# One transformer block on eight cores: maxima tiles and expert pieces in pairs, y read in one copy, the last projections in more banks

## The chip, the cores and the metric

The kernel runs on the 8 cores of one Trainium2 chip. Each core computes 512 of the 4096 tokens (two batches of 2048, four cores each) and nothing is exchanged between cores. The metric is the device time in microseconds of the slowest core, as a median of runs.

## What is computed

```python
xn = layernorm(x)                       # x: (2, 2048, 128)
# attention, 16 heads of width 8
q = heads(xn @ q_w.T + q_b) / sqrt(8);  k = heads(xn @ k_w.T + k_b);  v = heads(xn @ v_w.T + v_b)
attn = softmax(q @ k.T) @ v;            a = merge(attn) @ out_w.T + out_b
# experts: softmax gate over 8, top 2; gate of e is count(e in top 2) * (sum of the two values)
for e in range(8):
    inter = xn @ wi.T + bi + (xn @ lora_A[e].T) @ lora_B[e].T        # 512 wide
    f += gate[e] * (relu(inter) @ wo.T + bo)
return x + a + f
```

Only two experts differ from zero for a token, and count times the sum of the values is the same for both. So the kernel forms two hidden layers per token (slot 0 and slot 1), adds them, multiplies by `wo` once, and scales the result by the sum of the two values, `vs`.

## The kernel before

**Tiling.** A core holds the queries of its 512 tokens and all 2048 keys. q and k are split into three bf16 parts each; six products of parts stand as 48 rows of `qM` and `kM`, so a score is one bf16 matmul. Three further rows of `qM` hold the row maximum (in three bf16 parts), which the matmul subtracts.

**Maxima.** Ahead of the scores of a head, its row maxima are found: 8 maxima tiles per head, each 128 queries by 1024 keys (two matmuls, one for each half of the array's rows), in one of two PSUM pairs of banks `psM[:, m % 2]`. DVE reduces each (line 570). `max_scores(m)` waits until the tile two before it is reduced (line 834). Pool's `cut(h)` joins the maxima and splits them in three parts, PE's `visit(h)` transposes them into a bank, ACT's `read_rows(h)` copies them out, and Pool's `send_rows(h)` issues two small DMAs that put them into `qM`. The scores of head h wait for these (line 888).

**Scores and products.** The loop over t (`NSTEP` = 128 steps, 8 to a head) issues the maxima tile 16 steps ahead, the two score tiles of the step (keys 2t, 2t+1) in a ring of three banks `psE`, and the products with v of two steps before (`PV_LAG`). ACT takes the exponential of each score tile (line 714). Products start at t = 3, with those of two steps at once, behind the reading of y (line 905), since both use the bank `psO`. With `t >= TAIL` (114) the banks of the maxima join the ring.

**Experts.** The hidden layer is cut into four chunks f. `base(f)` multiplies by `wi`, `low_rank(n)` adds the part of chunk and slot `ORDER[n]`, ACT applies the ReLU (line 688), Pool's `hidden(f)` adds the two slots, `second(f)` multiplies by `wo` and accumulates y in `psO`. These fp32 pieces are written into the order of PE by the list `EXPERTS`: ahead of the loop, 16 maxima tiles and 16 pieces alternate one by one (lines 876 to 882); `second(3)` comes in the loop at t = 1 (line 931). ACT's `read_y` (lines 692 to 698) scales y by `vs` in four instructions, one per token tile; Pool adds it to the residual in `y_tok` (line 462). ACT's order is a fixed list: its ReLUs, with `read_rows(0)` behind the fifth (`ROWS_BEHIND`), then per step two exponentials, with `read_y` behind those of t = 1.

**The end.** Behind the last products ACT saves `psO` in two halves, PE projects four token tiles, for the even and the odd head of the last pair (lines 952 and 955), DVE forms the reciprocals and combines the even part (606, 609), ACT scales the odd part (728), Pool adds both (477), and two DMAs store the result. Even projections use two banks, odd ones two; the third and fourth tile wait until the first and second are read (lines 951 and 954).

Each engine runs its own list in order, with semaphores between them; SP issues all large DMAs.

## Time and profile before

| | |
|---|---|
| runs, median (lowest to highest) | 204.26 us (204.16 to 204.94) |
| profiled execution, device time | 204.11 us |
| its span, slowest core (all cores) | 202.3 us (201.5 to 202.3) |
| PE busy | 191.7 us, 95% |
| DVE busy | 173.3 us, 86% |
| ACT busy | 163.4 us, 81% |
| POOL busy | 87.3 us, 43% |
| chain that ended last | PE 82%, DMA 5%, SPq 3%, ACT 2%, DVE 2%, POOL 2% |

Times in the rows below are microseconds from the start of the span of the slowest core. A timeline row gives start, length, engine, line of the kernel, operation, what it writes and reads, how many such instructions are merged, and in brackets the idle time of the engine before it and what ended that. L12 is line 12 of the kernel. PE is the matmul engine, DVE the vector engine, ACT the scalar engine, POOL the general engine, SP the one that issues DMAs. Busy times of PE are modelled, since matmuls overlap; the start times are the better measure.

### The profile page before, as it was taken

The numbers are of one execution on the slowest core, as the hardware profiler recorded it, in microseconds if no ns is written. First come the engines' busy times: TensorE is split into PE (matmuls) and PEld (weight loads), VectorE is DVE, ScalarE is ACT, GpSimd is POOL, SyncE is SP. The second block draws the span as 40 slices with busy tenths as digits, with TensorE's granted clock in tenths as the row PEclk, the third lists the DMA queues.
The fourth block names the chain that finished last, engine by engine and source line by source line (L and its number), as shares of the span: only waits on it lengthen the run. The fifth ranks groups of instructions, "written<-read, shape, count | busy, mean of one in ns | idle before, by whom it ended". The sixth has DMA issues, their size and how long they took to land.

```text
span 202.2 us, 4881 instructions; the slowest of 8 cores (201.5 to 202.3 us)
## 1 busy us (share of the span) xinstructions
PE 191.7 (95%) x1762; PEld 74.8 (37%) x1763; DVE 173.3 (86%) x222; ACT 163.4 (81%) x328; POOL 87.3 (43%) x230
## 2 busy tenths in 40 slices
PE   6798989999899999999999999999999999999992
PEld 6664832255233333233332333333333333332361
DVE  4668679979799999999999999999999999955432
ACT  3177633335899999999999999999999999999962
POOL 1650294658643455328343732633283346322003
PEclk9999999999999999999999999999999999999999
DMA  6922449970030404132240000000000000000001
GB/s 134 280 75 49 102 129 295 291 197 17 2 102 20 117 5 112 40 101 56 78 98 24 14 5 2 1 18 3 3 5 14 1 1 16 1 0 18 2 3 52
DMA packets 12780, 12.56 MB, mean 62 GB/s; under 512 B 2484, under 2 KB 11668, under 8 KB 12756
## 3 DMA queue, kind: packets, MB, share of 16 engines
q1 hardware_dynamic: 11588, 12.01, 22.2%
q8 instruction: 14, 0.23, 0.5%
q0 software_dynamic: 1024, 0.11, 0.4%
q10 hardware_dynamic: 144, 0.13, 0.2%
q14 instruction: 10, 0.08, 0.1%
HBM read 7.29 MB, written 4.19 MB: 57 GB/s over the span
## 4 chain that ended last, share of the span: by engine, by line
PE 82%; DMA 5%; SPq 3%; ACT 2%; DVE 2%; POOL 2%; issue 2%; POOLq 0%; ACTq 0%; DVEq 0%
PE psO L913 34%; PE psM L837 19%; PE psE L893 15%; PE psE L862 3%; DMA x<-in_x 3%; SPq L298 2%; PE psO L869 2%; PE psE L771 2%; DMA qM<-m_rows 1%; DMA kM<-k_slots 1%; ACT probs L714 1%; PE psO L862 1%; PE psM L761 1%; POOL qM L449 1%; PE psM L921 1%
## 5 line engine op out<-in xcount | busy, mean ns | idle before, releaser
L570 DVE TENSOR_REDUCE pmax<-psM 128x1 f32<-128x1024 f32 x128 | 147.5, 1216 | 5.2 <-PE psM L837 5.1
L714 ACT ACTIVATE probs<-psE 128x512 f32<-128x512 f32 x244 | 130.1, 600 | 4.1 <-PE psE L893 1.3
L913 PE MATMUL psO<-probs,v_aug 128*30 128x256 f32 x1024 | 81.2, 390 | 0.7 <-ACT x L705 0.3
L893 PE MATMUL psE<-qM,kM 51*128 51x512 bf16 x244 | 51.5, 379 | 1.2 <-ACT probs L714 1.1
L837 PE MATMUL psM<-kM,qM 48*128 48x512 bf16 x256 | 49.9, 386 | 0.9 <-DMA kM<-k_slots 0.9
L449 POOL DMA_DIRECT2D qM<-m_rows x32 | 18.8, 586 | 48.2 <-ACT m_rows L681 48.2
L913 PEld LDWEIGHTS psO<-probs,v_aug 128*30 128x30 f32 x1024 | 20.2, 106 | 35.3 <-issue 27.2
L837 PEld LDWEIGHTS psM<-kM,qM 48*128 48x128 bf16 x256 | 12.3, 92 | 52.5 <-issue 44.5
L893 PEld LDWEIGHTS psE<-qM,kM 51*128 51x128 bf16 x244 | 21.7, 94 | 16.0 <-ACT probs L714 9.8
L411 POOL TENSOR_SCALAR rowmax<-pmax 128x1 f32<-128x1 f32 x64 | 17.5, 280 | 20.4 <-DVE pmax L570 19.5
L688 ACT ACTIVATE hs<-psE,w_ffn 128x512 f32<-128x512 f32 x6 | 4.0, 686 | 7.7 <-PE psE L862 4.7
L441 POOL TENSOR_TENSOR sums<-x 30x256 f32<-30x256 f32 x12 | 8.7, 725 | 0.9
L477 POOL TENSOR_TENSOR xn<-xn 128x128 f32<-128x128 f32 x4 | 1.8, 454 | 13.8 <-ACT xn L728 13.8
L426 POOL TENSOR_TENSOR hT<-hs 128x512 f32<-128x512 f32 x4 | 5.1, 1271 | 5.3 <-ACT hs L688 5.3
L778 PE MATMUL psO<-ident 128*128 128x128 f32 x36 | 5.8, 338 | 1.6 <-POOL ident L368 1.6
L714 ACT ACTIVATE probs<-psM 128x512 f32<-128x512 f32 x12 | 6.9, 646 | 0.0
L862 PE MATMUL psE<-amT,w_ffn 128*128 128x512 f32 x12 | 6.8, 644 | 0.0
L620 ACT COPY xnT<-psE 128x512 f32<-128x512 f32 x4 | 2.3, 585 | 5.3 <-PE psE L743 5.3
L497 DVE BATCH_NORM_STATS2 stats<-x 128x6 f32<-128x128 f32 x16 | 3.5, 279 | 3.6 <-DMA x<-in_x 3.6
L391 POOL TENSOR_TENSOR am<-ga,mask 128x512 f32<-128x512 f32 x2 | 2.1, 1058 | 10.2 <-DVE mask L553 6.9
L778 PEld LDWEIGHTS psO<-ident 128*128 128x128 f32 x36 | 5.6, 251 | 1.6 <-POOL ident L368 1.6
L602 DVE TENSOR_TENSOR xn<-psM,y_tok 128x384 f32<-128x384 f32 (+1 forms) x2 | 0.9, 426 | 6.1 <-PE psM L921 6.1
(118 smaller groups left out, 151.0 us busy)
## 6 DMA issues: line engine op xcount, KB each, us to landing
kM<-k_slots SPq DMA_DIRECT2D x32, 96.0 KB, 2.7
qM<-q_slots SPq DMA_DIRECT2D x16, 96.0 KB, 2.7
k_slots<-parts SPq DMA_DIRECT2D x4, 336.0 KB, 3.7
x<-in_x SPq DMA_DIRECT2D x4, 256.0 KB, 5.4
k_slots<-parts SPq DMA_DIRECT2D x4, 224.0 KB, 3.5
w_ffn<-in_w_ffn SPq DMA_DIRECT2D x1, 834.0 KB, 8.7
qM<-m_rows POOLq DMA_DIRECT2D x32, 3.0 KB, 1.7
k_slots<-parts SPq DMA_DIRECT2D x4, 112.0 KB, 3.8
```

What stands on the lines that cost most here:

```text
L298: sp.dma_start(dst[rows, a:b, t0:t0 + G], src).then_inc(stored[r][g], 16)
L411: pool.tensor_scalar(rowmax[:, i, qt:qt + 1], pmax[:, i, qt, 0:1], pmax[:, i, qt, 1:2], None, ALU.max).then_inc(rowmax_ready, 1)
L426: pool.tensor_tensor(hT[:, f, :], hs[f % 2][0][:], hs[f % 2][1][:], ALU.add).then_inc(h_ready, 1)
L441: pool.tensor_tensor(share(out[:], q), group(src, q), group(moved[q], q), ALU.add).then_inc(sums_ready, 1)
L449: pool.dma_start(qM[r:r + NPART, h, :].rearrange("n (t q) -> n t q", q=P), m_rows[h % 2][:]).then_inc(rows_loaded[h % 2], 16)
L570: dve.tensor_reduce(pmax[:, h % 2, qt, c:c + 1], psM[:, m % 2, :, :], AX.XY, ALU.max).then_inc(m_done, 1)
L714: act.activation(probs[:, n % NPB, :], ring(n), ACT.Exp).then_inc(exp_done, 1)
L778: pe.matmul(dst[:, 0:P], ident[:], ident[:], start=True, stop=True)
L837: mm = pe.matmul(psM[:, m % 2, half, :], qM[rows, h, qt * P:(qt + 1) * P], kM[rows, h, c * G:(c + 1) * G], start=True, stop=True)
L862: pe.matmul(z_bank(f), lora_b[:, f * P:(f + 1) * P], amT[s][:], start=False, stop=(s == 1), skip_group_check=True).then_inc(z_ready, 1)
L893: pe.matmul(ring(n), kM[rows, h, s * P:(s + 1) * P], qM[rows, h, :], start=True, stop=True).then_inc(scores_ready, 1)
L913: mm = pe.matmul(tiled(psO[32 * g:32 * g + VROWS, 0:HQ]), v_aug[:, key_tile(s, half), h // 2, w0:w0 + VROWS], share(probs[:, (2 * u + half ...
```

## The change

- The 16 maxima tiles and the expert pieces ahead of the loop go two by two: tiles 2k and 2k+1, then pieces 2k and 2k+1. `visit(0)` stands behind the maxima tiles of k = 5, ahead of that pair's pieces. The order of the low-rank pieces changes: both slots of chunks 0 and 1 come first, so that Pool's `hidden(1)` can follow sooner; it now stands ahead of `send_rows(0)`.
- `second(2)` moves from ahead of the loop into it, at t = 0; `second(3)` stays at t = 1.
- `read_y` becomes one copy of 512 columns without `vs`; Pool multiplies y by `vs`.
- On DVE, `normalise(3)` comes ahead of the first `low_part`.
- The end uses one more bank for even and one more for odd projections, so only the fourth tile waits, for the first one's readers. One small matmul (`warm`) ahead of the last products is dropped.

```diff
@@ EXPERTS, ORDER, banks of the end
-FIRST_VISIT, ROWS_BEHIND = 10, 4
+FIRST_VISIT, ROWS_BEHIND = 5, 4
-        ORDER = [(0, 0), (1, 0), (0, 1), (2, 0), (1, 1), (3, 0), (2, 1), (3, 1)]
+        ORDER = [(0, 0), (1, 0), (0, 1), (1, 1), (2, 0), (3, 0), (2, 1), (3, 1)]
-        even_bank = [psE[:, j % 2, j // 2 * 2 * D:j // 2 * 2 * D + D + 2] for j in range(GT)]
-        odd_bank = [(psE[:, 2, :], psM[:, 1, 0, :])[j % 2][:, j // 2 * D:j // 2 * D + D] for j in range(GT)]
-        EXPERTS = [("base", 1), ("fill", "am0"), ("fill", "am1"), ("low_rank", 0), ("low_rank", 1), ("base", 2), ("low_rank", 2),
-                   ("base", 3), ("low_rank", 3), ("low_rank", 4), ("low_rank", 5), ("second", 0), ("low_rank", 6), ("second", 1),
-                   ("low_rank", 7), ("second", 2)]
+        even_bank = [t[:, a:a + D + 2] for t, a in ((psE[:, 0, :], 0), (psE[:, 1, :], 0), (psM[:, 1, 1, :], 0), (psE[:, 0, :], 2 * D))]
+        odd_bank = [t[:, a:a + D] for t, a in ((psE[:, 2, :], 0), (psM[:, 1, 0, :], 0), (psO, 0), (psE[:, 2, :], 2 * D))]
+        EXPERTS = [("base", 1), ("fill", "am0"), ("fill", "am1"), ("low_rank", 0), ("low_rank", 1), ("base", 2),
+                   ("low_rank", 2), ("low_rank", 3), ("base", 3), ("low_rank", 4), ("low_rank", 5), ("low_rank", 6),
+                   ("low_rank", 7), ("second", 0), ("second", 1)]
@@ Pool
-            for f in range(FC):
-                hidden(f)
-                if f == 0:
-                    cut(0)
-                    send_rows(0)
+            hidden(0)
+            cut(0)
+            hidden(1)
+            send_rows(0)
+            hidden(2)
+            hidden(3)
             cut(1)
...
             pool.wait_ge(y_read, 1)
+            pool.tensor_tensor(y[:], y[:], vs[:].unsqueeze(2).broadcast_to([P, GT, D]), ALU.mult).then_inc(xob_step, 1)
+            pool.wait_ge(xob_step, 4)
             pool.tensor_tensor(y_tok[:], y[:], xob[:], ALU.add).then_inc(y_done, 1)
@@ DVE
             normalise(2)
+            normalise(3)
             low_part(0, 0)
-            normalise(3)
@@ ACT, read_y
-                act.wait_ge(vs_ready, 1)
                 act.wait_ge(y_ready, 1)
-                for j in range(GT):
-                    ins = act.activation(y[:, j, :], y_bank[:, j, :], ACT.Identity, scale=vs[:, j:j + 1])
-                ins.then_inc(y_read, 1)
+                act.copy(y[:], y_bank).then_inc(y_read, 1)
@@ PE, ahead of the loop
-            for k in range(max(STEPS + LEAD, len(EXPERTS))):
-                if k < STEPS + LEAD:
-                    max_scores(k)
-                for do, which in EXPERTS[k:k + 1]:
-                    work[do](which)
+            for k in range((STEPS + LEAD) // 2):
+                max_scores(2 * k)
+                max_scores(2 * k + 1)
                 if k == FIRST_VISIT:
                     visit(0)
+                for do, which in EXPERTS[2 * k:2 * k + 2]:
+                    work[do](which)
@@ PE, in the loop and behind it
-                if t == Y_STEP:
-                    second(FC - 1)
+                if t <= Y_STEP:
+                    second(FC - 1 - Y_STEP + t)
...
-            warm(psM[:, 0, 1, :], 1)
             products(NSTEP - 1)
...
-                if j >= 2:
-                    pe.wait_ge(even_ready, j - 1)
+                if j == GT - 1:
+                    pe.wait_ge(even_ready, 1)
...
-                if j >= 2:
-                    pe.wait_ge(odd_ready, j - 1)
+                if j == GT - 1:
+                    pe.wait_ge(odd_ready, 1)
```

## Rows read from the trace of the kernel before

**Rows 1.** Busy us of each engine (instructions), granted clock, DMA share, GB/s, by stretch.

```profile
80.00:120.00 40.00, 39.91 (x427) 12.72 (x425) 39.95 (x36) 38.76 (x78) 17.96 (x51) 1.00 0.21 54
...
195.00:202.30 7.30, 3.21 (x28) 2.46 (x20) 2.54 (x10) 1.91 (x6) 1.81 (x4) 1.00 0.11 36
```

**Rows 2.** Timeline of the first 20 us: DVE, then PE; start us, us.

```profile
15.31 0.75 DVE L515 TENSOR_SCALAR parts<-psM,w_qk 128x512 bf16<-128x512 f32 x1 [1.73 <-PE psM L789]
...
16.46 1.01 PE L743 MATMUL psE<-ident,xn 128*128 128x128 f32 x4 [0.20 <-ACT xnT L620]
17.30 0.38 PE L789 MATMUL psM<-parts,minus_bf 128*128 128x512 bf16 x1
...
19.91 0.39 PE L789 MATMUL psM<-parts,minus_bf 128*128 128x512 bf16 x1 [0.51 <-ACT parts L638]
```

**Rows 3.** Timeline of PE ahead of the loop.

```profile
25.30 0.39 PE L837 MATMUL psM<-kM,qM 48*128 48x512 bf16 x2
26.13 1.12 PE L771 MATMUL psE<-xnT,w_ffn 128*128 128x512 f32 x2 [0.44 <-ACT v_aug L630]
27.19 0.39 PE L837 MATMUL psM<-kM,qM 48*128 48x512 bf16 x2
...
43.52 1.16 PE L869 MATMUL psO<-w_ffn,hT 128*128 128x128 f32 x8 [0.16 <-POOL hT L426]
...
47.63 0.38 PE L893 MATMUL psE<-qM,kM 51*128 51x512 bf16 x2
...
48.06 0.38 PE L893 MATMUL psE<-qM,kM 51*128 51x512 bf16 x1
48.69 0.39 PE L893 MATMUL psE<-qM,kM 51*128 51x512 bf16 x1 [0.25 <-ACT probs L714]
49.01 1.16 PE L869 MATMUL psO<-w_ffn,hT 128*128 128x128 f32 x8
...
51.95 0.39 PE L893 MATMUL psE<-qM,kM 51*128 51x512 bf16 x1 [0.81 <-ACT probs L714]
```

**Rows 4.** Timeline of DVE: reductions one behind another.

```profile
27.62 5.80 DVE L570 TENSOR_REDUCE pmax<-psM 128x1 f32<-128x1024 f32 x5 [0.66 <-PE psM L837]
```

**Rows 5.** Timeline of ACT: y is read.

```profile
50.27 1.14 ACT L697 ACTIVATE y<-psO,vs 128x128 f32<-128x128 f32 x4 [0.16 <-PE psO L869]
```

**Rows 6.** Page, costliest groups: a copy of 512 columns by ACT.

```profile
L620 ACT COPY xnT<-psE 128x512 f32<-128x512 f32 x4 | 2.3, 585 | 5.3 <-PE psE L743 5.3
```

**Rows 7.** Timeline of Pool: the first sum of the hidden layer.

```profile
35.39 1.27 POOL L426 TENSOR_TENSOR hT<-hs 128x512 f32<-128x512 f32 x1 [2.78 <-ACT hs L688]
```

**Rows 8.** Line 449, DMAs of the rows: head 0 (core 5, core 0), then all heads.

```profile
DMA to landing us min/median/max: 3.6/3.8/4.1
...
DMA to landing us min/median/max: 4.5/4.6/4.7
...
DMA to landing us min/median/max: 1.6/1.7/4.1
```

**Rows 9.** Timeline of PE in the loop: maxima tiles behind a visit, twelve heads apart.

```profile
62.60 0.39 PE L837 MATMUL psM<-kM,qM 48*128 48x512 bf16 x2
...
63.70 0.39 PE L837 MATMUL psM<-kM,qM 48*128 48x512 bf16 x2
...
172.57 0.39 PE L837 MATMUL psM<-kM,qM 48*128 48x512 bf16 x2
```

**Rows 10.** Timeline of the end: PE, then DVE, then ACT.

```profile
194.52 0.39 PE L778 MATMUL psM<-ident 128*128 128x128 f32 x2
194.84 0.64 PE L913 MATMUL psO<-probs,v_aug 128*30 128x256 f32 x8
...
197.15 0.46 PE L952 MATMUL psE<-w_end,x 128*128 128x130 f32 x2
...
197.65 0.17 DVE L606 RECIPROCAL r_last<-psE 128x2 f32<-128x2 f32 x1 [0.18 <-PE psE L952]
...
193.80 0.59 ACT L714 ACTIVATE probs<-psE 128x512 f32<-128x512 f32 x1
```

## The prediction

> **What bounds the kernel now.** I first read the spans of the cores in the table of the profile. The profiled execution took 204.11 us, the slowest core spans 202.3 us, so 1.8 us lie around the span; the median of the three runs, 204.26, is 0.15 above. The cores differ by under 1 us, so one core's chain stands for all.
>
> Next, the busy time by stretch [rows 1]: between 80 and 120 us PE and DVE are both busy for all but 0.1 of 40 us, at a granted clock of 1.00 (the level of 2.4 GHz), and ACT for 38.8. Which of the first two leads is seen from the work of one head: the maxima tile behind the visit of head 2 stands at 62.60 and the one behind the visit of head 14 at 172.57 [rows 9]. That is 109.97 us for 12 heads of 8 steps, 9.164 us a head, or 1.146 a step. DVE needs 1.14 for a reduction directly behind another (five take 5.80 us from 27.62, with 1.23 for one alone: (5.80 - 1.23) / 4 = 1.14 [rows 4]). So the loop goes at about the pace of both, with little slack on DVE (9.164 - 8 x 1.14 = 0.04 us a head by this). Nothing in the loop is changed from its fourth step on. So I treat it as a rigid block, and the last reduction, the rows of head 15 and their DMA move along with it. What counts is **when the block begins** (the products just behind the scores of step 3 at 51.95 [rows 3]) and **how long the end takes** after the last products.
>
> Ahead of the block PE is the bound. From the first maxima tile at 25.30 to the start of the last second-layer piece at 49.01 its rows follow one another with three gaps [rows 3]: 25.62 to 26.13 (base 1 waits for ACT to read a bank), 0.2 us before the piece at 43.52 (Pool's sum), and 0.63 us before scores 3 at 48.69, which wait for the first exponential though they could have run beside scores 2 at 48.06. Then PE stands again, ahead of the scores at 51.95, for ACT: ACT reads y in four instructions from 50.27 for 1.14 us [rows 5], and exponential 4 stands behind them.
>
> **The change, part by part.**
>
> *Normalisation of the last tokens sooner.* DVE stands idle for 1.73 us before its first low part at 15.31, and normalises the tokens of group 3 only behind that. The four transposes of PE at 16.46 follow it one by one and take 1.01 us, the taking of a part behind them starts at 17.30, and on this chain hang DVE's next low part, the gate's logits, ACT's exponential of the gate and the high part for which PE stands 0.51 us before 19.91 [rows 2]. Moved ahead, the four instructions fit into the 1.73 us. The transposes are then done near 16.85, and the taking waits for ACT's middle part of group 1, due near 17.05. So PE's 19.91 comes **0.23** earlier, and as PE has no gap from there to 25.30, so do the first maxima. Bounds: 0, if the first keys' DMA is what holds the maxima, and 0.5.
>
> *Pairs.* Scores ahead of an fp32 piece cost 0.32 us (48.69 to 49.01), while bf16 work behind bf16 work costs 0.22 a step (two of them from 47.63 to 48.06) [rows 3]. So each switch from bf16 to fp32 costs 0.10. Until the last second-layer piece there are now 17 such switches (16 pieces taken singly, one in the loop); with eight pairs and two pieces in the loop there are 10. That takes off 7 x 0.10 = 0.70 us. The fp32 work is the same.
>
> *Waits.* PSUM has two maxima banks, so the second tile of a pair waits for the reduction of the second tile of the pair before. A pair with two long pieces is 2 x 1.06 (26.13 to 27.19 [rows 3]) + 0.22 + 0.32 = 2.66 us on PE. On DVE a pair is 0.43 (from PE's 27.19 to DVE's 27.62 [rows 3, 4]) + 1.14 + 1.23 + about 0.15 until PE goes on = 2.95, less the 0.22 at which the second tile stands: 2.73. The two are nearly equal. Followed through by these durations, with the short transposes of am in the first pairs: second tile of pair 1 at 28.23 in place of 28.00, of pair 2 at 30.70 in place of 30.41, of pair 4 0.05 late, tile 16 0.15 late; together 0.72. Bounds: nothing, and 0.3 for each of eight pairs, 2.4. Tile 1 slips into the gap ahead of base 1, which shrinks it from 0.50 to 0.28. The gap before 43.52 and the 0.63 before scores 3 go, since scores 0 and 1 have a second-layer piece of 1.09 us behind them while ACT works. What is late next is the visit of head 0: it comes ahead of the last three low-rank pieces now, and everything in PE's queue stands behind it. It needs Pool's cut, and the cut follows hidden(0), as before. Hidden(0) runs from 35.39 to 36.66 now [rows 7], and four maxima and the cut take 2.1 us more; the second low-rank piece of chunk 0 comes some 0.25 later in the new order, so the cut ends near 39.0 and PE, there at 38.9, waits 0.19 (bounds 0 and 1). Waits: 0.50 + 0.23 + 0.63 = 1.36 before, 0.28 + 0.72 + 0.19 = 1.19 after. With the 0.70 that is **0.87 us** earlier for the last second-layer piece; I carry 0.9.
>
> *Pool's order.* Hidden(1) ahead of the sending of the rows costs the rows one 1.27 us sum but lets ReLU of chunk 3 go on. Read rows(0) stands on ACT behind the fifth ReLU, near 39.5; the sum ends near 40.3. So the two DMAs of the rows are issued at about 40.3 in place of 40.84. Behind them on Pool are hidden(2), hidden(3) and cut(1); by the same durations hidden(3) ends at 45.3, and the last product of ReLU that it serves is wanted on PE at 48.1. That is covered by 2.8 us; without this cover each late microsecond would be on the path.
>
> *Two second-layer pieces in the loop.* PE's work is the same. ACT now gets its first scores 1.4 us earlier, so exponentials 0 to 3 are done at about 49.3, when y is ready, and none stands between y and its reading.
>
> *y in one copy.* A 128x512 copy out of PSUM takes 585 ns [rows 6], against 1.14 us [rows 5]. ACT's copy is on the path: exponential 4 is queued behind it and scores 7 wait for exponential 4. That takes off 0.55 us. The copy no longer waits for vs. The multiplication goes to Pool, one broadcast operation of 128x512, for which the nearest row is Pool's sum of the same size, 1.27 us [rows 7]. Pool gets y at about 49.9, multiplies until 51.2, adds until 52.5, and then sends the rows of head 1, which ACT has read at about 52.5 (scores 7 now near 50.5, then zeroing and two units of products, 1.4 us, the visit and the reading). So it costs nothing; with the cover gone it would be up to 1.27 of the 1.8 us that the rows of head 1 have to spare ahead of step 8.
>
> Sum ahead of the block: 0.23 + 0.9 + 0.55 = **1.68 us**. (The times of day given for the new order leave the 0.23 out.) PE would then stand idle some 0.6 us until exponential 4 is done, so the next limit is still ACT's reading of y.
>
> *The end.* The small matmul dropped ahead of the last products stands from 194.52 to 194.84 [rows 10]: 0.32 at most, 0.22 for its two passes, I take 0.27. The last exponential ends at 193.80 + 0.59 = 194.39, so nothing else holds the products. Then the banks: the third even projection at 197.15 waited for the first to be combined; with its own bank it can follow at 196.92. After that DVE sets the pace, 0.47 per token tile (reciprocal and combination, directly behind each other): its third reciprocal comes at 197.39 in place of 197.65 [rows 10], 0.26 sooner, and ACT and Pool follow it. Together **0.52 us** (bounds 0.2 and 0.8). Only the fourth projections still wait for a combination that is done by then.
>
> Total 1.68 + 0.52 = 2.20: 204.11 - 2.20 = 201.91 for the profiled execution, and **202.1 us** as a median.
>
> **The rivals.**
>
> *The rows of head 0, or the keys of heads 2 and 3, come late.* Scores 0 start at about 46.1 in place of 47.63 [rows 3]. The second DMA of the rows is issued near 41.6 and takes 4.1 us, so it lands at 45.7 on core 5; on core 0 the two take 4.5 to 4.7 us, against 1.7 where the queues are empty [rows 8], and core 0 runs some 0.3 us behind core 5. Issued half a microsecond earlier they land 0.9 us (core 5) or about 0.4 us (core 0) ahead of need. If they landed no earlier than now, core 0 would lose 0.3 to 0.5, with other cores as bad up to 1: 202.5 to 203.1. The Trainium skill, DMA: Bandwidth & Descriptors, section Queues, rings and completion order, says that each DMA engine takes turns between its queues, packet by packet. By that rule the rows, on Pool's queue, would not wait for all that SP has issued, and an earlier issue would be an earlier landing; the 4.1 against 1.7 us show a share of the engines and agree.
>
> *Pairing gives nothing back.* If the waits for DVE and for the visit come to their upper bounds (2.4 and 1.0), they eat the 0.70 and most of the 1.36 of old waits, and the copy's 0.55. Then only the start and the end are gained: 203.5. For it speaks that the two sides of a pair are within 0.1 us; against it, that DVE's rows have no wait of their own that grows.
>
> *Slower: the loop falls into another phase.* Each head holds 9.164 - 8 x 1.10 (62.60 to 63.70 [rows 9]) - 0.04 (the visit) = 0.32 us of short PE waits for ACT, at the step after the visit and around the save. If ACT, now begun earlier, lost as much again at each of 15 heads, that is 4.8 us: 206.9. It decides against the change from 2.20 / 15 = 0.15 us a head. Against it speaks that ACT stands still before step 4, waiting for the visit of head 1, so that each of its later steps begins from the same place; every pair of heads repeats the same spacing.
>
> *The clock.* A granted clock of 1.2 GHz in the last stretch would double PE's part of it, some 1.5 us of matmuls from the last products on: 203.6. The Trainium skill, TensorE: Matmul & The Clock Gate, section What's actually happening, says that activity releases the throttle, which speaks for small matmuls in gaps and against dropping one. By that rule alone the time would be 203.6; the clock is 1.00 in the stretch from 195 us on, where PE is busy for 3.2 of 7.3 us [rows 1], and the dropped matmul is 0.2 us in a dense stretch, so I give it little.
>
> **How the numbers follow.** The forecast, 201.7 to 202.5, has 0.60. Waits that vanish altogether, down to 201.0, have 0.08. Late rows or keys have 0.13, 202.5 to 203.1. Pairing without gain has 0.08 and the clock 0.03, near 203.5. The other phase has 0.08, near 206.9. The range 201.2 to 203.6 leaves out the slow case and the end of the quick one. A measurement of this kernel tells 0.5%, 1.0 us, from no change. Faster by more than that, below 203.24: 0.60 + 0.08 + 0.12 = 0.80. Within it: 0.12. Slower: 0.08.
>
> **What would show it.** In the profile after: the transposes at 16.46 before taking 0.6 us; the last second-layer piece starting near 47.9 (49.01 now); scores 7 near 50.3 (51.95 now); reading of y one instruction of about 0.59 us that starts near 49.2; the visit of head 0 near 38.9 with a wait of 0.2 before it; the second maxima tile of some pairs waiting up to 0.3 us for DVE; visits still 9.16 us apart; and from the last products to the last Pool addition 0.25 us less. A wait for the rows ahead of scores 0, or heads more than 9.2 us apart, would show the prediction wrong.

## The result and the profile after

The changed kernel takes **201.50 us** (median of four runs, 200.87 to 202.44), the kernel before 204.27 beside it: a ratio of 0.9853 with a 95% interval of 0.9827 to 0.9878. That is 2.8 us faster, where 2.2 were forecast (202.1); the range, 201.2 to 203.6, holds it. The profiled execution took 200.87 us; its slowest core, core 6, spans 199.1. One execution of the kernel with y in four instructions (206.67 us) and one of the kernel with the pairs alone (223.65 us) were 2% and 10% slower than the others of their kernel and are left out of the medians below.

The page of the changed kernel: the engines' busy time, and the granted clock by slices.

```profile
PE 189.9 (95%) x1760; PEld 75.7 (38%) x1761; DVE 172.9 (87%) x222; ACT 162.9 (82%) x325; POOL 88.0 (44%) x231
...
PEclk9999999999999999999999999999999999999998
```

The last slice, with the 8, is from 194.1 us on: the granted clock is 1.00 from 191 to 195 us, and PE's work ends at 195.05. The spans of the cores go from 197.4 us (core 4) to that of the longest; the medians of the two dies are 198.9 and 198.8:

```profile
core 6: 199.1 us, clock 0.997
```

Where did the 3.2 us between the two slowest cores go? I cut both spans at the same events, and give beside them the medians over all eight cores, since the cores start their maxima at different moments. Each event is the start of an instruction in a core's timeline.

| from, to | slowest core: before, after | median of cores: before, after | forecast of the difference |
|---|---|---|---|
| start, first maxima tile | 25.30, 25.29 | 25.6, 25.3 | -0.23 |
| first maxima tile, last second-layer piece | 23.71, 21.74 | 23.21, 21.74 | -0.87 |
| last second-layer piece, scores 7 | 2.94, 2.38 | 2.94, 2.38 | -0.55 |
| scores 7, visit of head 15 | 129.32, 129.47 | 129.24, 129.24 | 0 |
| visit of head 15, scores of head 15 | 4.55, 4.22 | 3.97, 4.00 | 0 |
| scores of head 15, last products | 9.02, 8.80 | 9.17, 8.92 | -0.27 |
| last products, last Pool addition | 4.05, 3.78 | 4.05, 3.77 | -0.25 |
| last Pool addition, end | 3.39, 3.39 | 3.39, 3.39 | 0 |

**The start** ([rows 2] of before). Timelines of the changed kernel, core 6 (start, duration, engine, line, operation, number of instructions, idle time ahead of them and who ended it): DVE, then PE.

```profile
13.59 1.11 DVE L509 TENSOR_SCALAR xn<-x,mv,rstd 128x128 f32<-128x128 f32 x4 [0.40 <-POOL rstd L376]
...
15.70 0.60 PE L743 MATMUL psE<-ident,xn 128*128 128x128 f32 x4
16.69 0.39 PE L789 MATMUL psM<-parts,minus_bf 128*128 128x512 bf16 x1 [0.39 <-ACT parts L646]
...
21.93 2.84 PE L756 MATMUL psE<-w_ga_v,xnT 128*128 128x128 f32 x24
25.29 0.61 PE L837 MATMUL psM<-kM,qM 48*128 48x512 bf16 x4 [0.51 <-DMA kM<-k_slots]
```

The four normalisations at 13.59 now stand ahead of the low part of 14.92, the transposes at 15.70 take 0.60 in place of 1.01, and the taking behind them waits for ACT (0.39). The projections of v start at 21.93, 0.6 us sooner than the 22.53 of before. But then PE waits 0.51 us for the DMA of the first keys, and the first maxima stand at 25.29, where they stood at 25.30 [rows 3]. That is core 6 now and core 5 before, and core 5 did not wait for its keys; by the medians of the cores the start is 0.3 sooner.

**Ahead of the loop** ([rows 3]). PE of the changed kernel:

```profile
27.32 0.39 PE L837 MATMUL psM<-kM,qM 48*128 48x512 bf16 x2
28.13 0.39 PE L837 MATMUL psM<-kM,qM 48*128 48x512 bf16 x2 [0.42 <-DVE pmax L573]
...
29.90 0.88 PE L837 MATMUL psM<-kM,qM 48*128 48x512 bf16 x4
...
32.63 0.60 PE L837 MATMUL psM<-kM,qM 48*128 48x512 bf16 x4
33.16 1.13 PE L862 MATMUL psO<-amT,w_ffn 128*128 128x512 f32 x2
34.12 1.02 PE L862 MATMUL psE<-amT,w_ffn 128*128 128x512 f32 x2
35.08 0.78 PE L837 MATMUL psM<-kM,qM 48*128 48x512 bf16 x4
...
37.71 0.61 PE L837 MATMUL psM<-kM,qM 48*128 48x512 bf16 x4
38.51 0.22 PE L853 MATMUL psE<-ident_bf,m_parts 128*12 128x128 bf16 x1 [0.19 <-POOL m_parts L422]
...
47.03 1.16 PE L869 MATMUL psO<-w_ffn,hT 128*128 128x128 f32 x8
...
49.41 0.39 PE L893 MATMUL psE<-qM,kM 51*128 51x512 bf16 x1 [0.25 <-ACT probs L714]
```

Two pieces and two tiles take 35.08 - 32.63 = 2.45 us: 0.53 for the tiles (to 33.16) and 0.96 for each piece, where a piece between two tiles took 1.06 (26.13 to 27.19 [rows 3]). A wait is read here as the distance of two starts less what the same work takes where nothing holds it. The tile at 28.13 stands 0.81 behind the one at 27.32, where 0.22 is the rule: 0.60 of wait. In the pairs at 29.90 and 35.08 the tiles take 0.81 and 0.71 in place of 0.53: 0.28 and 0.18. The visit stands 0.80 behind the pair at 37.71, where two tiles ahead of bf16 work take 0.43: 0.37. The eighth pair, for which no row is shown, has 0.15 (43.06 to 43.74). Together 1.58 us.

**y** ([rows 5]). ACT, then Pool:

```profile
47.14 1.09 ACT L714 ACTIVATE probs<-psE 128x512 f32<-128x512 f32 x2 [0.56 <-PE psE L893]
48.23 0.58 ACT L698 COPY y<-psO 128x512 f32<-128x512 f32 x1
48.76 1.58 ACT L714 ACTIVATE probs<-psE 128x512 f32<-128x512 f32 x3
...
48.96 1.04 POOL L463 TENSOR_TENSOR y<-y,vs 128x512 f32<-128x512 f32 x1 [0.45 <-ACT y L698]
...
51.77 1.16 POOL L449 DMA_DIRECT2D qM<-m_rows  x2 [0.41 <-ACT m_rows L684]
```

Exponentials 0 to 3 end at 48.23, just as y is ready, y is one instruction of 0.58 us that follows without idle time, and exponential 4 follows at 48.76. Pool's product takes 1.04 us. Pool is free at 51.4, ahead of the read rows of head 1, and sends them at 51.77.

**The loop** ([rows 1, 9] of before) is the same to 0.1 us; the stretch from 80 to 120 us (wall, then busy time of PE, its weight loads, DVE, ACT and Pool, granted clock, DMA share, GB/s):

```profile
80.00:120.00 40.00, 39.91 (x424) 12.68 (x423) 39.95 (x36) 38.70 (x77) 17.57 (x52) 1.00 0.20 50
```

**The end** ([rows 10]): PE, then Pool.

```profile
191.48 0.49 PE L921 MATMUL psM<-w_ffn,rest 128*128 128x128 f32 x2
191.90 0.64 PE L913 MATMUL psO<-probs,v_aug 128*30 128x256 f32 x8
...
193.98 0.39 PE L951 MATMUL psM<-w_end,x 128*128 128x130 f32 x2
...
194.29 1.83 POOL L480 TENSOR_TENSOR xn<-xn 128x128 f32<-128x128 f32 x4 [13.40 <-ACT xn L728]
```

The last products follow the projection 0.42 behind (0.64 before, with the small matmul between). The third even projection starts at 193.98 and waits for nobody, and Pool's four additions run without a gap.

### The profile page after: what moved, and what is told of

It reads as the page before. It is cut to its first block, busy times and chain, and to the rows that moved or that the text cites. A ratio compares the mean times of both kernels' runs of the same rounds, so it can differ in the third digit from the quotient of the medians.

```text
span 199.1 us, 4873 instructions; the slowest of 8 cores (197.4 to 199.1 us)
## 1 busy us (share of the span) xinstructions
PE 189.9 (95%) x1760; PEld 75.7 (38%) x1761; DVE 172.9 (87%) x222; ACT 162.9 (82%) x325; POOL 88.0 (44%) x231
## 4 chain that ended last, share of the span: by engine, by line
PE 82%; SPq 3%; DVE 3%; DMA 3%; POOL 3%; ACT 2%; issue 2%; POOLq 0%; DVEq 0%; ACTq 0%
PE psO L913 35%; PE psM L837 19%; PE psE L893 15%; PE psO L778 3%; SPq L298 2%; DVE pmax L573 2%; PE psE L862 2%; PE psO L869 2%; ACT probs L714 1%; DMA kM<-k_slots 1%; DMA qM<-m_rows 1%; PE psM L761 1%; PE psM L921 1%; PE psE L743 1%; PE psM L893 1%
## 5 line engine op out<-in xcount | busy, mean ns | idle before, releaser
L837 PE MATMUL psM<-kM,qM 48*128 48x512 bf16 x256 | 49.2, 386 | 1.0 <-DMA kM<-k_slots 0.5
L778 PE MATMUL psO<-ident 128*128 128x128 f32 x36 | 6.7, 373 | 1.6 <-POOL ident L368 1.6
L778 PEld LDWEIGHTS psO<-ident 128*128 128x128 f32 x36 | 6.5, 285 | 1.6 <-POOL ident L368 1.6
L862 PE MATMUL psE<-amT,w_ffn 128*128 128x512 f32 x12 | 6.3, 618 | 0.0
```

What stands on the lines that cost most here:

```text
L778: pe.matmul(dst[:, 0:P], ident[:], ident[:], start=True, stop=True)
L837: mm = pe.matmul(psM[:, m % 2, half, :], qM[rows, h, qt * P:(qt + 1) * P], kM[rows, h, c * G:(c + 1) * G], start=True, stop=True)
L862: pe.matmul(z_bank(f), lora_b[:, f * P:(f + 1) * P], amT[s][:], start=False, stop=(s == 1), skip_group_check=True).then_inc(z_ready, 1)
```

## The experiments

The question was why pairing gave twice what I had worked out, what the rest of the change is worth, and what holds the kernel now. In the table, "phase" is the median over the eight cores of the time from the first maxima tile to the last second-layer piece, and "to scores 7" that from the first maxima tile to scores 7. These are the sharper measures: the total also holds when the keys of the slowest core arrive.

The kernels ran in three groups, each on another chip beside the kernel before, and the ratio is to that one: 204.40 us beside single tiles, second(2) ahead, y in four and the old order; 204.68 beside the normalisation, the old end and the first runs of the two kernels with am ahead; 204.15 beside the rest. The changed kernel stood beside others only in the last group. So totals are compared by their ratios, and a difference of 0.2% between two of them is within the intervals.

| kernel | median us | ratio to before (95%) | phase | to scores 7 |
|---|---|---|---|---|
| before | 204.27 | 1 | 23.21 | 26.15 |
| changed | 201.50 | 0.9853 (0.9827 to 0.9878) | 21.74 | 24.13 |
| changed, again (`a2_again`) | 201.51 | 0.9868 (0.9853 to 0.9883) | 21.75 | 24.14 |
| single tiles again (`e1_singles`) | 202.77 | 0.9927 (0.991 to 0.9944) | 22.56 | 24.94 |
| before with the pairs alone (`e8_pairs_alone`) | 203.07 | 0.9952 (0.9935 to 0.9968) | 22.06 | 25.00 |
| second(2) ahead of the loop (`e2_second_ahead`) | 202.86 | 0.992 (0.9904 to 0.9937) | 22.05 | 24.43 |
| y in four instructions (`e3_y_in_four`) | 202.98 | 0.9919 (0.9897 to 0.9941) | 21.75 | 24.69 |
| old order of pieces and of Pool (`e6_old_order`) | 205.13 | 1.0024 (1.0005 to 1.0043) | 24.04 | 26.42 |
| normalisation behind (`e5_norm_behind`) | 201.93 | 0.9866 (0.9829 to 0.9903) | 21.92 | 24.30 |
| old end (`e4_old_end`) | 202.13 | 0.9864 (0.9831 to 0.9897) | 21.75 | 24.13 |
| am ahead of the maxima (`g1a_am_ahead`) | 201.06 | 0.9813 (0.9782 to 0.9844) | 21.31 | 23.69 |
| the same again (`g1a_repeat`) | 201.16 | 0.9856 (0.9839 to 0.9873) | 21.31 | 23.70 |
| am ahead, second(2) in the loop (`g1b_am_ahead_loop`) | 201.63 | 0.9838 (0.9803 to 0.9873) | 21.85 | 24.23 |
| three pieces in the first block (`g2_long_first_block`) | 201.27 | 0.986 (0.9845 to 0.9875) | 21.72 | 24.11 |

### Single tiles in the changed kernel

```diff
-            for k in range((STEPS + LEAD) // 2):
-                max_scores(2 * k)
-                max_scores(2 * k + 1)
-                if k == FIRST_VISIT:
+            for k in range(STEPS + LEAD):
+                max_scores(k)
+                if k == 2 * FIRST_VISIT + 1:
                     visit(0)
-                for do, which in EXPERTS[2 * k:2 * k + 2]:
+                for do, which in EXPERTS[k:k + 1]:
```

> The changed kernel with its 16 maxima tiles and 15 pieces alternating one by one again; the order of the pieces, both second-layer pieces in the loop, the copy of y and the end stay as changed. In the changed kernel's profile 21.74 us lie between the first maxima tile and the last second-layer piece, of which PE waits 1.58. Theory of the prediction (only a switch from bf16 to fp32 costs anything, 0.10 us, so singles have 7 more): 21.74 - 1.58 + 0.70 + some 0.3 of waits left = 21.2 us, so singles would be 0.5 us faster than the changed kernel. Rival (an fp32 piece that has another fp32 piece at one of its sides takes 0.96 us in place of 1.055, so pairs also take 0.095 off each of 14 pieces): 21.74 - 1.58 + 0.70 + 1.33 + 0.3 = 22.5 us, so singles are 0.7 us slower than the changed kernel, some 201.6 for a profiled 200.9.

Measured: a phase of 22.56 (22.5 by the rival, 21.2 by the price of the prediction), and 202.77 us. PE of this kernel, its slowest core:

```profile
30.37 0.39 PE L837 MATMUL psM<-kM,qM 48*128 48x512 bf16 x2
30.69 1.12 PE L862 MATMUL psE<-amT,w_ffn 128*128 128x512 f32 x2
31.75 0.39 PE L837 MATMUL psM<-kM,qM 48*128 48x512 bf16 x2
```

A single round takes 31.75 - 30.37 = 1.38 us: 0.32 for the tile and 1.06 for the piece. So two rounds are 2.76, where a pair is 2.45: **each block of fp32 pieces that is saved between bf16 work is worth 0.31 us**. Of this 0.11 is the way in (0.53 for two tiles in place of 2 x 0.32), which is the 0.10 of the prediction; 0.20 lies in the pieces (2 x 0.96 in place of 2 x 1.06), which the prediction had kept at 1.06. Seven blocks fewer are 2.17 us. Against this stand the 1.58 us of waits of the pairs. PE's single rounds follow one another without these, but for 0.18 behind the last of them, where two tiles take 0.61 (45.74 to 46.35) in place of 0.43. So singles should be 2.17 - 1.58 + 0.18 = 0.77 us longer, and on the four cores whose rounds have no other wait they are: 22.51 against 21.74.

The total rose by more than this, 0.6% or 1.2 us by the ratios. The first maxima stand at 25.7 by the median of the cores, 0.4 later than in the changed kernel, though everything ahead of them is the same.

### The pairs alone, in the kernel before

```diff
-FIRST_VISIT, ROWS_BEHIND = 10, 4
+FIRST_VISIT, ROWS_BEHIND = 5, 4
@@ ORDER, Pool's hidden(1), and the loop over pairs as in the change; EXPERTS keeps second(2) ahead of the loop
+                   ("low_rank", 7), ("second", 0), ("second", 1), ("second", 2)]
```

> The kernel before with the pairs, the new order of the pieces and of Pool's sums and the visit at the sixth pair, but with second(2) ahead of the loop, y read in four scaled instructions, the old end and the old place of the normalisation. Theory (each block of fp32 passes costs 0.31 us beside its passes of 0.43, so 16 + 1 blocks going to 8 + 1 save 8 x 0.31 = 2.5, against waits of 1.6 in place of 0.7): from the first maxima to the last second-layer piece 22.05 us as in the kernel with second(2) ahead, 1.2 to 1.6 less than the 23.2 to 23.7 of before, and the time 1.2 to 1.6 us less than before's. Rival (the prediction's 0.10 a switch): 0.80 saved and 1.0 more of waits: no faster than before.

This is the grouping with the order of pieces and of Pool's sums that belongs to it. Measured: a phase of 22.06, 1.15 less than before, as far as 22.05 was forecast; the time to scores 7 is 25.00, also 1.15 less; 203.07 us, a ratio of 0.9952. That is 1.0 to 1.1 us less in all, a little under the 1.2 to 1.6 forecast. The rival, no gain, is out. Its rows on core 2 (line numbers are one higher):

```profile
29.01 0.39 PE L838 MATMUL psM<-kM,qM 48*128 48x512 bf16 x2 [0.42 <-DVE pmax L571]
...
39.39 0.22 PE L854 MATMUL psE<-ident_bf,m_parts 128*12 128x128 bf16 x1 [0.19 <-POOL m_parts L422]
...
47.90 0.39 PE L894 MATMUL psE<-qM,kM 51*128 51x512 bf16 x1 [0.25 <-ACT probs L715]
```

The wait within the second pair and the one ahead of the visit are there as in the changed kernel, and so is the old wait of 0.25 and more ahead of scores 3 (47.90), which only the next part of the change removes.

### Second(2) ahead of the loop

```diff
-                   ("low_rank", 7), ("second", 0), ("second", 1)]
+                   ("low_rank", 7), ("second", 0), ("second", 1), ("second", 2)]
...
-                if t <= Y_STEP:
-                    second(FC - 1 - Y_STEP + t)
+                if t == Y_STEP:
+                    second(FC - 1)
```

> The changed kernel with second(2) ahead of the loop again, as the second piece of the last pair; all else as changed. If having two second-layer pieces in the loop is what lets ACT begin early and saves the 0.63 us wait for the first exponential, scores 3 wait again for exponential 0, and the switch saved by the pair (0.2) is set against it: 0.4 us slower than the changed kernel. Rival (y and exponential 4 set the start of the products anyway, and ACT still is free when y is ready): only the wait at scores 3 moves, the last second-layer piece ends 0.4 later and the products with it; with ACT behind (exponentials 0 to 3 end after y is ready) 0.8 us slower.

Measured: the phase is 0.31 longer and what follows is the same 2.38. So the piece in the loop is worth **0.3 us**: the wait for exponential 0 (0.63) goes, a block more (0.31) comes. The rival's 0.8 did not come, since y still finds ACT free. The total rose by more, 1.4 us (1.1 by the ratio to that of the changed kernel run again), and in the profiled execution the rest has another cause. Core 3 is its slowest (201.0 us, the next 199.9), and there PE waited for the first keys; the timeline, then stretches with the columns of the loop's row above:

```profile
25.90 1.04 PE L837 MATMUL psM<-kM,qM 48*128 48x512 bf16 x4 [2.18 <-DMA kM<-k_slots]
26.87 2.07 PE L771 MATMUL psE<-xnT,w_ffn 128*128 128x512 f32 x2
...
26.00:28.00 2.00, 2.00 (x6) 0.75 (x6) 1.45 (x2) 0.00 (x0) 2.00 (x2) 0.50 0.27 73
28.00:30.00 2.00, 2.00 (x10) 0.81 (x8) 0.99 (x2) 0.41 (x1) 2.00 (x3) 0.71 0.73 225
30.00:32.00 2.00, 1.86 (x10) 0.78 (x8) 2.00 (x2) 1.13 (x3) 0.94 (x1) 1.00 0.95 266
```

PE stands for 2.18 us; right behind, the granted clock is 0.50 (the level of 1.2 GHz), then 0.71, which is a mean over both levels, and base 1, the piece at 26.87, is shown with 2.07 us, where the changed kernel's pieces are 1.0 to 1.1. Its phase is 23.37, 1.3 more than that of the other cores.

In each of the other three executions, too, the slowest core (200.8 to 201.1 us) is one with a clock of 0.990 to 0.992, and in eight executions of the changed kernel no core is below 0.995. The instructions up to the first maxima are the same in both kernels, so the edit does not explain the wait; why every execution has such a core is open.

### y in four instructions

```diff
-                act.copy(y[:], y_bank).then_inc(y_read, 1)
+                act.wait_ge(vs_ready, 1)
+                for j in range(GT):
+                    ins = act.activation(y[:, j, :], y_bank[:, j, :], ACT.Identity, scale=vs[:, j:j + 1])
+                ins.then_inc(y_read, 1)
@@ Pool: the product by vs and the wait for it are left out
```

> The changed kernel with y read by ACT in four scaled instructions and without Pool's product by vs; all else as changed. Theory: exponential 4, and with it scores 7 and the first products, come 0.55 us later, so the time is 0.55 us more (profiled 201.4). Rival (the cover behind y is larger than it seems, or Pool's product costs elsewhere): no difference or under 0.2.

Measured: from the last second-layer piece to scores 7 it is 2.94 again, on all cores, against 2.38: **0.56 us**, as forecast. ACT of this kernel:

```profile
50.01 1.14 ACT L698 ACTIVATE y<-psO,vs 128x128 f32<-128x128 f32 x4
```

The median of 202.98 us is 1.5 above the changed kernel's, more than the edit explains; the slowest core is again one whose first maxima came late, behind a wait of 1.74 us for keys, with a granted clock of 0.50 from 28 to 30 us and a phase of 22.6 us.

### The old order of the low-rank pieces and of Pool's sums

```diff
-        ORDER = [(0, 0), (1, 0), (0, 1), (1, 1), (2, 0), (3, 0), (2, 1), (3, 1)]
+        ORDER = [(0, 0), (1, 0), (0, 1), (2, 0), (1, 1), (3, 0), (2, 1), (3, 1)]
...
-            hidden(1)
             send_rows(0)
+            hidden(1)
```

> The changed kernel with the old order of the low-rank pieces (chunk 2 slot 0 ahead of chunk 1 slot 1) and Pool's sending of the rows ahead of hidden(1); pairs and all else as changed. Theory: the visit needs the ReLU of chunk 1 slot 1, which is now the fifth low-rank piece, ending just ahead of the visit; the visit waits 0.1 to 0.3 us longer, and ReLU of chunk 3 waits for hidden(1) behind the two DMA issues (1.34 us), which the last low-rank piece needs: 0.3 to 1.0 us slower. Rival (both are covered): no difference.

Measured: 205.13 us, no faster than before; the phase is 24.04, 2.3 more, on the cores 0, 2, 4 and 7 1.9 more. PE, core 0:

```profile
42.99 1.10 PE L862 MATMUL psE<-amT,w_ffn 128*128 128x512 f32 x2 [1.69 <-ACT hs L691]
43.92 1.05 PE L869 MATMUL psO<-w_ffn,hT 128*128 128x128 f32 x8
```

The last low-rank piece waits 1.69 us for the ReLU of chunk 3. That waits for Pool's hidden(1), which ends at 42.06 behind the cut, the reading of the rows (1.00 us of idle) and two DMA issues (1.34):

```profile
39.44 1.34 POOL L449 DMA_DIRECT2D qM<-m_rows  x2 [1.00 <-ACT m_rows L684]
40.79 1.27 POOL L426 TENSOR_TENSOR hT<-hs 128x512 f32<-128x512 f32 x1
```

So this order, to which I had given nothing, carries the pairs. The run undoes two things at once. By these rows the 1.69 us hang on Pool's order; of the order of the pieces they show only a visit that waits for a ReLU, 0.14 us longer than in the changed kernel. No run has one without the other.

On three of the cores, 1, 3 and 6, the wait costs again (phases of 25.0 to 25.2), as on core 1 (timeline, then stretches):

```profile
43.27 1.60 PE L862 MATMUL psE<-amT,w_ffn 128*128 128x512 f32 x2 [1.70 <-ACT hs L691]
44.66 1.91 PE L869 MATMUL psO<-w_ffn,hT 128*128 128x128 f32 x8
...
43.00:45.00 2.00, 1.73 (x4) 0.97 (x5) 0.75 (x1) 0.80 (x3) 1.22 (x1) 0.68 0.84 216
45.00:47.00 2.00, 2.00 (x12) 1.41 (x10) 0.00 (x0) 0.59 (x1) 1.38 (x3) 0.50 0.30 84
```

The granted clock is 0.68, then 0.50, right behind the wait, and the second-layer piece at 44.66 is shown with 1.91 us, where core 0 has 1.05. On core 0, with 1.69 in place of 1.70 us of the same wait, the clock stayed at 1.00, and so it did on cores 2, 4, 5 and 7. Core 5 has a phase of 24.46 for another reason: it waited 1.80 us for the first keys, and its clock was 0.50 from 28 to 30 us. Cores 1, 3 and 6 had waited 1.2 to 1.5 us for the first keys, cores 0, 2, 4 and 7 under 0.5; whether that plays a part no run shows.

### The normalisation behind the first low part

```diff
-            normalise(3)
             low_part(0, 0)
+            normalise(3)
```

> The changed kernel with the normalisation of token group 3 behind the first low part again; all else as changed. In the changed kernel's profile the projections ahead of the first maxima end 0.6 us sooner than before, but the maxima then wait 0.51 us for the first keys' DMA. Theory now: the keys hold the first maxima, so putting the normalisation back costs under 0.2 us (0.5 us of idle before the first maxima goes, their start stays near the cores' 25.3 of now). Rival (the prediction): the first maxima, and all behind them, come 0.23 later, and base 1, which waits for ACT's copy of v, 0.5 later: 0.3 to 0.5 us slower than the changed kernel.

Measured: 201.93 us, a ratio of 0.9866 where the changed kernel has 0.9853 and 0.9868, so no difference: the first maxima stand between 24.6 and 26.1 on its eight cores (median 25.7), in the changed kernel between 24.0 and 25.6 (25.3). PE's row on core 0:

```profile
25.79 0.61 PE L837 MATMUL psM<-kM,qM 48*128 48x512 bf16 x4 [0.62 <-DMA kM<-k_slots]
```

Even with the old order PE stands 0.62 us for the keys here, and on cores 2, 3 and 7 it stands 0.66 to 2.03. On cores 1 and 5 it does not wait: it comes from the projections of v within 0.03 us. So the keys are last on some cores, not on all. Over all profiles with the same work of PE ahead of them, the first maxima stand at 25.52 on average with the old order (24 cores) and at 25.34 with the new (56 cores). That is 0.2 sooner, where single cores scatter by 0.4 to 0.5: near the 0.23 of the prediction, and not shown apart from nothing.

### The old end

```diff
@@ even_bank, odd_bank and the waits for even_ready and odd_ready from j >= 2 on, as before
             project_pairs(2, 3)
+            warm(psM[:, 0, 1, :], 1)
             products(NSTEP - 1)
```

> The changed kernel with the old banks and waits of the last projections and the small matmul ahead of the last products; all else as changed. Theory: from the scores of head 15 to the last products 0.25 us more (one matmul), from there to the last Pool addition 4.05 in place of 3.77 us: together 0.5 us slower than the changed kernel. Rival (the clock needs the matmul, or the output DMA sets the end): no difference.

Measured: from the scores of head 15 to the last products 9.19 in place of 8.92, from there to the last addition 4.05 in place of 3.77: 0.27 + 0.28 = 0.55 us by the medians. The first part is a little too much. Where the rows of head 15 come late, the stretch behind the scores is shorter, 8.80 in place of 8.97, and the changed kernel has more such cores. Cores without that have 9.19 and 8.97, so the matmul is worth 0.22 us and the whole end **0.50 us**. The total, 202.13 us, does not show it: its ratio is 0.9864, the changed kernel's 0.9853 and 0.9868, and the scatter of the slowest core is larger than 0.5 us. It is the phases that show the end's part. PE of this kernel: the third even projection, at 195.44, stands 0.45 behind the start of the row before it, where the new end has 0.22 (193.76 to 193.98):

```profile
194.99 0.39 PE L955 MATMUL psM<-w_end,x 128*128 128x128 f32 x2
195.44 0.46 PE L952 MATMUL psE<-w_end,x 128*128 128x130 f32 x2
```

### The changed kernel again

> The changed kernel unaltered, beside the three others of this call. 201.5 us within 0.5; from the first maxima to the last second-layer piece 21.7 us on undisturbed cores. Theory on the spread of the runs: where PE waits 2 us for the first keys, the granted clock falls to 0.5 for the next stretch and that core's 21.7 become 23 or more; a core without that wait shows none of it.

Measured: 201.51 us, and a phase of 21.74 to 21.76 on five cores. My theory of the spread holds only in part. Core 3 has 22.88 without having waited for the first keys:

```profile
45.55 0.39 PE L837 MATMUL psM<-kM,qM 48*128 48x512 bf16 x2 [1.10 <-DMA kM<-k_slots]
```

The 17th maxima tile, the first of head 2, waits 1.10 us for the keys of head 2. The granted clock stayed at 1.00. So the rival of late keys is real in the changed kernel, on single cores (core 7 waits 0.53).

### Am ahead of the first maxima

```diff
+            fill("am0")
             for k in range((STEPS + LEAD) // 2):
@@ EXPERTS
+        EXPERTS = [("base", 1), ("fill", "am1"), ("low_rank", 0), ("low_rank", 1), ("base", 2), ("low_rank", 2),
+                   ("low_rank", 3), ("base", 3), ("low_rank", 4), ("low_rank", 5), ("low_rank", 6), ("second", 0),
+                   ("low_rank", 7), ("second", 1), ("second", 2)]
@@ second(3) alone in the loop, at t = 1; in the second kernel second(2) at t = 0, and one piece behind each of the last two pairs
```

> The changed kernel with the first transposes of am ahead of the first maxima, in the 0.5 us in which PE waits for the keys, the pieces behind them each one place sooner, and second(2) as the lone third piece ahead of the loop. Theory: of PE's waits (1.58 us) the 0.60 and 0.28 for DVE shrink, since longer pieces stand in the first pairs; the last second-layer piece starts 0.5 to 0.9 us sooner: 0.5 faster than the changed kernel. Rival (the keys of heads 2 and 3 and the rows of head 0, which land at 43.9 to 44.9 while the 17th maxima tile stands at 44.9, hold the loop's start): at most 0.2 faster, with a wait for a DMA ahead of that tile.

> As the kernel with am ahead, but second(2) stays in the loop at step 0 and the last two pairs of maxima tiles have one piece each behind them. Theory: 0.3 to 0.6 us faster than the changed kernel, ACT again idle ahead of y. Rival (short pairs make PE wait for DVE, and the keys' DMA holds the 17th maxima tile): no difference, or 0.3 slower, with waits for DVE at the last pairs.

Measured: the first gains 0.44 us to scores 7 (23.69), near the 0.5 forecast for the total, and takes 201.06 us; its last second-layer piece comes 0.43 sooner, less than the 0.5 to 0.9 forecast. The second gains nothing (24.23; 201.63), where 0.3 to 0.6 was forecast. PE of the first:

```profile
25.29 0.60 PE L752 MATMUL psE<-ident,am 128*128 128x128 f32 x4
26.26 0.61 PE L837 MATMUL psM<-kM,qM 48*128 48x512 bf16 x4 [0.37 <-DMA kM<-k_slots]
...
29.10 0.39 PE L837 MATMUL psM<-kM,qM 48*128 48x512 bf16 x2 [0.42 <-DVE pmax L573]
...
31.33 0.61 PE L837 MATMUL psM<-kM,qM 48*128 48x512 bf16 x4
```

The transposes at 25.29 fill the wait for the keys, of which 0.37 is left, and the pair at 31.33 has no wait. Only the 0.60 ahead of the second pair's second tile (29.10) is left of the early ones. In the other kernel the short last pairs give it back: there PE's idle time ahead of a maxima tile, ended by DVE, is 0.74 us on every core. The first kernel also puts second(2) ahead of the loop, which alone cost 0.3 us; what the transposes are worth without this no run shows. Beside the changed kernel on one chip:

> The kernel with the first am transposes ahead of the first maxima and second(2) ahead of the loop, beside the changed kernel on the same chip. From its phases (23.69 us from the first maxima to scores 7, the changed kernel 24.13): 0.4 us faster than the changed kernel. Rival (the start of the first maxima and the clock after that wait scatter by more): no difference that can be told.

Measured: 201.16 us against 201.51, a time to scores 7 of 23.70 against 24.14. The intervals of the ratios, 0.9839 to 0.9873 and 0.9853 to 0.9883, overlap, so it is the phases that show the 0.4 us, not the totals. It is the fastest kernel of this study.

### Three pieces in the first block

```diff
+        PIECES = [[("base", 1), ("fill", "am1"), ("low_rank", 0)], [("low_rank", 1), ("base", 2)],
+                  [("low_rank", 2), ("low_rank", 3)], [("base", 3), ("low_rank", 4)], [("low_rank", 5), ("low_rank", 6)],
+                  [("second", 0), ("low_rank", 7)], [("second", 1)], [("second", 2)]]
```

> As that one, but the first pair of maxima has three pieces behind it (base 1, am 1, low-rank 0) and the last two pairs one each. Theory: the 0.60 us that the second tile of the second pair waits for DVE goes, since 2.45 us of fp32 work stand ahead of it: from the first maxima to scores 7 23.1 to 23.3 us, 0.4 faster than the kernel before it. Rival (Pool's chain cut, hidden(1), ReLU of chunk 3 has too little time ahead of the last low-rank piece, or the short last blocks make PE wait for DVE): those waits appear and nothing is gained.

Measured: 24.11 to scores 7, no gain, 201.27 us. PE of this kernel:

```profile
28.81 0.60 PE L837 MATMUL psM<-kM,qM 48*128 48x512 bf16 x4
...
44.62 0.39 PE L837 MATMUL psM<-kM,qM 48*128 48x512 bf16 x2 [0.74 <-DVE pmax L573]
...
46.88 0.39 PE L837 MATMUL psM<-kM,qM 48*128 48x512 bf16 x2 [0.25 <-DVE pmax L573]
```

The wait of 0.60 in the second pair is gone (at 28.81 both tiles stand in one row), but with one piece behind each of the last two pairs PE waits for DVE: 0.9 us ahead of the tile at 44.62 and 0.4 ahead of 46.88. As forecast by the rival, the wait has moved.

## Why the prediction was right, and where not

- **The direction** was right, and the size low: 2.8 us for 2.2, 3.2 for 2.2 between the profiled executions. The measured 201.50 lies in the band that the prediction kept for waits that vanish altogether, and they did not vanish, they grew; the price of a switch made up for it. Right was also the view that the loop is a rigid block: 129.24 us from scores 7 to the visit of head 15 in both kernels, and in every experiment within 0.1 but the one with the old order (129.46). The rival of another phase did not occur.
- **Pairs: the step that failed is the price of a switch**, 0.10 us, worked out from scores ahead of an fp32 piece (0.32) against bf16 behind bf16 (0.22). It counts only the way in; the rounds show 0.31 a block, since a piece behind a piece is shorter too. Seven blocks fewer are 2.17 us in place of 0.70.
- **Waits:** 1.19 forecast, 1.58 measured. The kinds and places were right (second tile of the second and third pair, the visit, a little later), the first was 0.60 for 0.23, which fits pieces that ran faster than I had set at an unchanged pace of DVE; the visit 0.37 for 0.19. With 1.36 of old waits the two give 2.17 - 0.22 = 1.95, and the phase gained 1.97 on the slowest core, where I had 0.87. The experiment with single tiles and the one with the pairs alone show the pairs' part: 0.8 and 1.15.
- **One core's chain stood for all,** as the spans differ by under 1 us. It does not: the 0.50 ahead of base 1 was a wait of core 5, whose maxima started early. Five of the eight cores of before had a phase of 23.20 or 23.21, not 23.70, so by the medians the phase gained 1.47.
- **Second(2) in the loop:** right in kind, 0.3 net.
- **Pool's order** I treated as a detail that is covered. It is covered because it is as it is: the old order of pieces and of Pool costs 1.9 us, and on three cores up to 3.4 through the clock.
- **y in one copy:** 0.55 forecast, 0.56 measured, and ACT's reading of y is still what is late next (0.25 us of bracketed wait ahead of scores 7, at 49.41). Pool's product, 1.04 for the assumed 1.27, is hidden.
- **Start:** 0.23 forecast; the projections of v did begin 0.6 us sooner, but 0 came of it on the slowest core, where the bound "0, if the first keys' DMA is what holds the maxima" is what happened. Over all cores it is 0.2 to 0.3, not clear of their scatter.
- **Late rows or keys:** the rows of head 0 never held anything in the profile after; the keys of head 2 did, on single cores, 0.5 to 1.1 us. I had the mechanism among the rivals, and weighed it for the rows.
- **The end:** 0.52 forecast (0.27 and 0.25); 0.49 on the slowest core and 0.50 by undoing it (0.22 and 0.28). **The clock** did not fall for the missing matmul. It fell elsewhere, where PE waited for keys or for a ReLU. The Trainium skill, TensorE: Matmul & The Clock Gate, section What's actually happening, says that the default is the throttled state and activity releases it; the stretch with 0.50 behind a wait of 2.18 us agrees, the 1.00 behind the 1.69 us of core 0 shows that a wait of this length alone does not decide.

By sum on the slowest core: 0.01 + 1.97 + 0.56 - 0.15 + 0.33 + 0.22 + 0.27 = 3.21, of which 0.33 is a quicker landing of the rows of head 15, which the medians of the cores (3.97 and 4.00) show to be chance.

## What to carry to other kernels

Price a change of kind on TensorE by a whole round (from one bf16 tile to the next, with one piece between and with two), not by the gap at one side. When pieces are grouped, follow the consumer of the tiles and each chain that runs through another engine's queue: here, by the rows, one sum moved ahead of two DMA issues decided over most of 1.9 us. And where several cores run the same program, compare phases between events inside a core, since the arrival of one DMA can hide a gain of half a microsecond in the slowest core's total.

## What was not expected of the hardware

- A piece of fp32 work was 0.10 us shorter directly behind another than behind a bf16 tile (rounds of 1.38 for one, 2.45 for two).
- Waits of PE of 1.7 to 2.2 us were followed on some cores by a granted clock of 0.50 to 0.71 in the work right behind, which cost 1.3 us more on core 3 of the kernel with second(2) ahead. Of the waits for the first keys in the fourteen profiles the four longest (1.74, 1.80, 2.03 and 2.18 us) were followed by it, and none of the others, up to 1.52. Of the eight waits of 1.69 to 1.70 us for a ReLU three were, and the other five were followed by 1.00.
- The first maxima, on many cores released by the keys' DMA, stood anywhere from 24.0 to 26.3 us on the cores of one and the same start sequence. In seven of the fourteen profiles the slowest core was the one whose first maxima came last.
